# Joining two programs of an eight-stage kernel into one, with semaphores cleared midway and turns in other banks

### What does this kernel compute?

```python
x = L0_attn_x                                     # [16, 256, 256]
x = _layernorm(x + _L0_attn_ref(x, ...))          # a0: 16 heads, one shared K and V
x = _layernorm(x + _L0_ffn_ref(x, ...))           # f0: Hadamard transforms, silu
x = _layernorm(x + _L1_attn_ref(x, ...))          # a1: 16 heads of 16, rope, causal
x = _layernorm(x + _L1_ffn_ref(x, ...))           # f1: ternary weights, silu
x = _layernorm(x + _L2_attn_ref(x, ...))          # a2: latents; every token's own 16 heads attend to each other
x = _layernorm(x + _L2_ffn_ref(x, ...))           # f2: ternary weights, sigmoid
x = _layernorm(x + _L3_attn_ref(x, ...))          # a3: 32 heads of 8, 8 key heads, rope
x = _layernorm(x + _L3_ffn_ref(x, ...))           # f3: weights looked up in a table of 16, silu
```

### What was edited?

The two programs become one, under one `with` block. All semaphores belong to one pool that is cleared once, with one barrier, at the end. A new stage `recycle` has GpSimd clear the semaphores of `a0`, `fold`, `prep` and `f0` during `f1`, whose numbers the later stages take again; every engine waits for that clear before its first step of `a2`. The first steps of `a2` are brought in among the last steps of `f1`.

```diff
+class Semaphores:
+    def __init__(self, nc, ctx):
+        self.nc, self.handles = nc, []
+        ctx.callback(self.clear)
...
+    def clear(self):
+
+        self.nc.clear_and_free_semaphores(self.handles)
+        self.nc.all_engine_barrier()
...
-    def clear_semaphores(self):
-
-        self.nc.clear_and_free_semaphores(self.sems)
-        self.nc.all_engine_barrier()
...
+def into_tokens(order, ffn, count, tokens, recycle):
+
+
+    bring(order, recycle, [("cleared", 0)], (ffn, "down", count - 4))
+    bring(order, tokens, [("set_up", 0), ("turn_x", 0)], (recycle, "cleared", 0))
+    bring(order, tokens, [("x_split", 0)], (ffn, "down", count - 3))
+    bring(order, tokens, [("bias_residual", 0), ("latents", 0)], (ffn, "measure", 1))
+    bring(order, tokens, [("project", 0), ("rotate", 0)], (tokens, "latents", 0))
...
+        def cleared(_):
+            eng.wait_ge(recycled, 1)
...
+            for sem, value in passed:
+                pool.wait_ge(sem, value)
+            pool.sem_clear(range(min(numbers), max(numbers) + 1)).then_inc(recycled, 1)
...
+        early = [sem for memory in (mem, fold_mem, prep, f0_mem) for sem in memory.sems]
+        recycled = m.sem("recycled")
+        recycle = recycle_stage(early, (a1.leaves[2], a1.leaves[4], (f1_ternary.done, f1_ternary.count)), recycled)
+        pool.release(early)
...
-            perform(nc, (start, a0, fold, f0, a1, f1), order)
...
+        order += in_order(recycle, a2, f2, a3, f3)
+        bring(order, recycle, [("clear", 0)], (f1, "hidden", 4))
+        into_tokens(order, f1, 16, a2, recycle)
...
-            from_heads(order, a3, f3, ("values", 15), ("values", 15), ("divide", 6))
-            perform(nc, (a2, f2, a3, f3), order)
+        from_heads(order, a3, f3, ("values", 15), ("values", 15), ("unstack", 7))
+        perform(nc, (start, a0, fold, f0, a1, f1, recycle, a2, f2, a3, f3), order)
```

```diff
-    leaves = {n: (h32_ready, SLOTS) for n in range(BANKS)}
+    leaves = {n: (h32_ready, SLOTS - BANKS + n + 1) for n in range(BANKS)}
...
-    UNSTACK, DIVIDE = (5, 6) if PER_GROUP == 2 else (7, 9)
+    UNSTACK, DIVIDE, TURNS_AT = (6, 7, 0) if causal else (5, 6, PER_GROUP // 2)
...
-        if at == 0 and 0 < g < GROUPS - 1:
+        if at == TURNS_AT and 0 < g < GROUPS - 1:
...
+    early_home_numbers = [3, 7, 4, 5] if causal else [7, 4, 5]
+    home_numbers = {"max": 7, "q": 7, "k": 3 if causal else 7, "unstack": 3 if causal else 7}
...
+        if causal:
+            scores = bank(2)[:, 0:TOK] if t == 0 else bank(p % 2)
+        else:
+            scores = pS[p % 2][:, t]
...
-            for t, (_, start, end) in enumerate(spans):
-                last = pe.matmul(of_tile(pS[p % 2], t), qT[:, s, b, t * P:(t + 1) * P], two_alone(s, kb, first)[:, :, start:end],
+            for t, (_, start, end) in reversed(list(enumerate(spans))):
+                if causal and t == 0 and p > 0:
+
+                    pe.wait_ge(first_tile_read, p)
+                last = pe.matmul(of_tile(p, t), qT[:, s, b, t * P:(t + 1) * P], two_alone(s, kb, first)[:, :, start:end],
                                  start=True, stop=not causal, skip_group_check=True)
...
-                    last = dve.tensor_reduce(to[:, t], of_tile(pS[p % 2], t), AX.X, ALU.max, negate=True)
-                last.then_inc(max_ready, 1)
+                    dve.tensor_reduce(to[:, t], of_tile(p, t), AX.X, ALU.max, negate=True).then_inc((first_tile_read, max_ready)[t], 1)
...
-            pool.wait_ge(*handed_over[0])
+            pool.wait_ge(*handed_over[3])
```

More of the change, by code:

```diff
@@ L56, in over_sequences, with take, release, __init__ @@
         body(b, b % 2, b == 0, b == SEQS - 1)
+class Semaphores:
+    def __init__(self, nc, ctx):
+        self.nc, self.handles = nc, []
+        ctx.callback(self.clear)
+    def take(self, name):
+        self.handles.append(self.nc.alloc_semaphore(name))
+        return self.handles[-1]
+    def release(self, handles):
+        for handle in handles:
+            self.handles.remove(handle)
+            self.nc.release_semaphore(handle)
+    def clear(self):
+        self.nc.clear_and_free_semaphores(self.handles)
+        self.nc.all_engine_barrier()
 class Memory:
-    def __init__(self, nc, ctx, name, room=None):
-        self.nc, self.ctx, self.name, self.room, self.sems = nc, ctx, name, room, []
+    def __init__(self, nc, ctx, name, room=None, pool=None):
+        self.nc, self.ctx, self.name, self.room, self.pool, self.sems = nc, ctx, name, room, pool, []
     def sb(self, name, shape, dt=F32):
@@ L1220, in heads_stage @@
     TURN_OUT, OUT = (pS[0][:, 0], pV), (pS[0][:, 1], pT)
[L1222 removed]
+    set_up, first_tile_read = m_.sem("set_up"), m_.sem("first_tile_read")
     sides_ready, v_ready, v_copied = m_.sem("sides_ready"), m_.sem("v_ready"), m_.sem("v_copied")
@@ L1233, in heads_stage, with place @@
     sides_bank = [pST[:, 0], pST[:, 1], pV, pV]
[L1234 to L1237, removed]
+    bank_of, waits_of, left = {}, {}, {}
+    def place(step, k, n):
+        early_turn = step == "turn" and n < sum(len(turns_of(g)) for g in range(AHEAD))
+        if early_turn:
+            number = early_home_numbers[n % len(early_home_numbers)]
+        else:
+            number = home_numbers[k[0] if step == "turn" else "unstack"]
+        waits = left.get(number)
+        if waits is None:
+            waits = {4: [(turned_parts, 2)], 5: [(turned_parts, 4)]}.get(number, [handed_over[3]] if number == 3 and 3 in handed_over else [])
+        return number, waits
+    early_home_numbers = [3, 7, 4, 5] if causal else [7, 4, 5]
+    home_numbers = {"max": 7, "q": 7, "k": 3 if causal else 7, "unstack": 3 if causal else 7}
     for step, k in schedule:
         if step == "turn":
[L1240 to L1245, removed]
-        elif step == "unstack":
[L1247 to L1254, removed]
+            number, waits = place(step, k, turn_count[k] - 1)
+            bank_of[k], waits_of[k] = bank(number), waits
+            left[number] = [(turn_copied, turn_count[k])] + ([(k_copied, k_order.index(k) + 1)] if k[0] == "k" else [])
+        elif step == "unstack":
+            number, waits = place(step, k, None)
+            bank_of[k], waits_of[k] = bank(number), waits
+            left[number] = [(o_ready, k + 1)]
     def by_tile(bank):
@@ L1262, in halves, with of_tile @@
         return bank.rearrange("p (a q) -> p a q", a=2)
-    def of_tile(banks, t):
-        keys = spans[t][2] - spans[t][1]
-        return banks[:, t, 0:2 * keys].rearrange("p (j q) -> p j q", j=2)
+    def of_tile(p, t):
+        if causal:
+            scores = bank(2)[:, 0:TOK] if t == 0 else bank(p % 2)
+        else:
+            scores = pS[p % 2][:, t]
+        return scores.rearrange("p (j q) -> p j q", j=2)
     def slots_of(pad, s, t):
@@ L1322, in turn @@
             which, s, i = k
[L1323 to L1326, removed]
+            for taken in waits_of[k]:
+                pe.wait_ge(*taken)
             if which == "max":
@@ L1333, in turn @@
             pad = f32(k_pad if which == "k" else q_pad)
-            bank = by_tile(turn_bank[k])
+            bank = by_tile(bank_of[k])
             for b in range(2):
@@ L1354, in scores @@
             if p < 2:
-                for taken in (2 * p, 2 * p + 1):
+                for taken in (0, 1, 2) if causal else (2 * p, 2 * p + 1):
                     if taken in handed_over:
@@ L1359, in scores @@
                 pe.wait_ge(max_ready, p - 1)
-            for t, (_, start, end) in enumerate(spans):
-                last = pe.matmul(of_tile(pS[p % 2], t), qT[:, s, b, t * P:(t + 1) * P], two_alone(s, kb, first)[:, :, start:end],
+            for t, (_, start, end) in reversed(list(enumerate(spans))):
+                if causal and t == 0 and p > 0:
+                    pe.wait_ge(first_tile_read, p)
+                last = pe.matmul(of_tile(p, t), qT[:, s, b, t * P:(t + 1) * P], two_alone(s, kb, first)[:, :, start:end],
                                  start=True, stop=not causal, skip_group_check=True)
-            if causal:
-                for t in range(TILES):
-                    last = add_mask(of_tile(pS[p % 2], t)[:, :, t * P:(t + 1) * P], consts["mask_qk"])
+                if causal:
+                    last = add_mask(of_tile(p, t)[:, :, t * P:(t + 1) * P], consts["mask_qk"])
             last.then_inc(scores_ready, 1)
@@ L1411, in unstack @@
         def unstack(n):
-            pe.wait_ge(*unstack_before[n])
-            pe.wait_ge(k_copied, n_k_before[n])
+            for taken in waits_of[n]:
+                pe.wait_ge(*taken)
             pe.wait_ge(quads_copied, n + 1)
-            bank = by_tile(pT)
+            bank = by_tile(bank_of[n])
             for half in range(2):
@@ L1475, in turn @@
             if which != "k":
-                nc.scalar.copy(qT[:, s, 2 * i:2 * i + 2].rearrange("p b q -> p (b q)"), turn_bank[k]).then_inc(turn_copied, 1)
```

(149 more changed lines are left out.)

132 lines of the change are left out of this document (4 added, 128 removed).

### Where does the old version spend its time?

How to read it: one execution, slowest core, us unless ns; L and a number is a source line. 1 busy time by engine, 2 the same in 40 slices (tenths; PEclk the granted TensorE clock), 3 DMA queues, 4 the chain that set the end, 5 groups by cost and what they waited for, 6 DMA issues and landing times. The chain is left out here.

```text
span 640.1 us, 9386 instructions; the slowest of 8 cores (636.4 to 640.1 us)
## 1 busy us (share of the span) xinstructions
PE 491.7 (77%) x3418; PEld 415.0 (65%) x3418; DVE 443.7 (69%) x783; ACT 297.9 (47%) x535; POOL 176.4 (28%) x167
## 2 busy tenths in 40 slices
PE   3779999886999765566788739896678578888793
PEld 2679998885799644444567737775677454544693
DVE  3778899986578867565737838999746785664453
ACT  3555565563377444666847621000033256667431
POOL 0222133955023615213411127455001310000001
PEclk9999999997999957787879967899788698999998
DMA  8498410000011200212002110010000100200000
GB/s 230 137 264 172 113 50 2 13 14 25 1 36 59 79 12 17 75 49 67 26 13 63 50 50 1 25 51 25 1 22 22 51 1 25 75 1 1 0 2 34
DMA packets 12429, 31.24 MB, mean 49 GB/s; under 512 B 2400, under 2 KB 4832, under 8 KB 12000
## 3 DMA queue, kind: packets, MB, share of 16 engines
q1 hardware_dynamic: 10560, 25.27, 14.4%
q0 software_dynamic: 1536, 4.72, 2.1%
q10 hardware_dynamic: 288, 0.66, 0.4%
HBM read 27.75 MB, written 2.88 MB: 48 GB/s over the span
## 5 line engine op out<-in xcount | busy, mean ns | idle before, releaser
L567 POOL TENSOR_SCALAR all_lut_bit<-all_lut_buffers 128x384 uint8<-128x384 bf16 (+1 forms) x36 | 44.5, 1235 | 119.5 <-DVE all_lut_buffers L546 86.1
L524 ACT ACTIVATE all_lut_buffers<-all_lut_low_bit,all_lut,all_lut_steps 128x384 f32<-128x384 bf16 x96 | 66.3, 704 | 10.2 <-DVE all_lut_buffers L546 10.1
L546 DVE COPY_PREDICATED all_lut_buffers<-all_lut_bit,all_lut_buffers 128x384 f32<-128x384 uint8 x84 | 65.0, 775 | 2.7 <-ACT all_lut_buffers L524 1.4
L692 POOL TENSOR_TENSOR all_rstd<-all_mean_var,all_eps 128x2 f32<-128x2 f32 x16 | 3.3, 206 | 214.8 <-DVE all_mean_var L682 214.6
L1492 ACT ACTIVATE a_probs<-banks 128x1024 f32<-128x1024 f32 (+1 forms) x48 | 45.9, 956 | 24.7 <-PE banks L1379 14.3
L1576 DVE TENSOR_REDUCE a_q_pad<-banks 128x4 f32<-128x1024 f32 x32 | 38.5, 1222 | 18.8 <-PE banks L1361 18.5
L832 PE MATMUL banks<-all_xT,f_act 128*128 128x256 f32 x280 | 45.1, 293 | 3.4 <-DVE all_xT L742 3.4
L1337 PE MATMUL banks<-all_ident,a_q_pad 128*128 128x128 f32 x128 | 24.3, 325 | 28.5 <-ACT a_kT L1483 14.7
L832 PE MATMUL banks<-all_xT,f_mul 128*128 128x256 f32 x280 | 43.3, 286 | 0.0
L832 PEld LDWEIGHTS banks<-all_xT,f_act 128*128 128x128 f32 x280 | 38.3, 195 | 4.7 <-DVE all_xT L742 4.4
L1337 PEld LDWEIGHTS banks<-all_ident,a_q_pad 128*128 128x128 f32 x128 | 17.5, 165 | 34.6 <-ACT a_kT L1483 16.4
(11 more groups left out here) (230 smaller groups left out, 1282.6 us busy)
## 6 DMA issues: line engine op xcount, KB each, us to landing
all_shared<-in_a_q SPq DMA_DIRECT2D x4, 512.0 KB, 9.9
a__26112_54<-in_a_out SPq DMA_DIRECT2D x3, 512.0 KB, 13.8
all_shared<-in_f_act SPq DMA_DIRECT2D x1, 1024.0 KB, 7.1
all_shared<-in_f_mul SPq DMA_DIRECT2D x1, 1024.0 KB, 10.2
all_shared<-in_f_down SPq DMA_DIRECT2D x1, 1024.0 KB, 12.7
a__26112_54<-in_f_act SPq DMA_DIRECT2D x2, 512.0 KB, 7.6
a__26112_54<-in_f_mul SPq DMA_DIRECT2D x2, 512.0 KB, 8.1
a__26112_54<-in_f_down SPq DMA_DIRECT2D x2, 512.0 KB, 5.9
```

What stands on the lines that cost most here:

```text
L524: self.nc.scalar.activation(self.leaf(c, v), self.low_bit[:, c % 2], ACT.Identity, scale=self.steps[:, v:v + 1], bias=self.lut[:, 2 * v:2 ...
L546: dve.copy_predicated(to, self.bit[:, c % 2, 3 - bit], of).then_inc(self.merged, 1)
L567: pool.tensor_scalar(to, of, self.THRESHOLDS[k], None, ALU.is_ge).then_inc(self.compared, 1)
```

### How long did it take before?

| | |
|---|---|
| time, median of 3 | 644.77 us |
| profiled execution, its own time | 641.95 us |
| profiled execution, span of the slowest core | 640.1 us |
| TensorE busy | 491.7 us (77%) |
| VectorE busy | 443.7 us (69%) |
| ScalarE busy | 297.9 us (47%) |
| GpSimd busy | 176.4 us (28%) |
| TensorE in the chain that ended last | 20% of the span |

### What did the forecast say?

The kernel was taken as a chain of eight dependent stages, where idle time between stages counts in full. Terms 7.5 + 3 + 4 + 2 = 16.5 us off 644.77 gave about 628.3 us, between 620 and 636.

### Faster or slower?

Run time went down by 5.6%.

The changed kernel takes 608.24 us (median of four runs, 606.61 to 609.50) against 644.15 us for the kernel before: a ratio of 0.944, with a 95% interval from 0.9412 to 0.9469. That is 36 us less, where 16.5 us less was forecast.

The account below looks back on a forecast made before the run.

Parts of the forecast that it names:

- One bank for turns and unstacking: Inside the second attention: separate banks remove waits of about 0.5 us each for some eight groups, 4 us.
- The joint of the two programs: From second feed-forward's last normalisation to third attention's first product: without clears and barrier, product starts 7.5 us earlier.
- The end: After the last stage, 634.0 to 640.1: one clear in place of six saves about 3 of 6.1 us.
- The fourth attention: In the fourth attention: earlier unstacking saves 2 us.
- The way to the other side: Second attention: first tile's one score bank costs 1.2 us for 16 pairs, GpSimd's clear delays; near 647 us; slower 0.06.

### Why was the prediction wrong?

It forecast the right direction and named the right four places, but less than half of the size: 16.5 us for 36. "Stretch" here is the time from the last layernorm of one stage to the first layernorm of the next, as a median of the eight cores where no core is named.

*One bank for turns and unstacking.* In the second attention one PSUM bank served the turns of keys and queries and the unstacking one after another, and the prediction put the waits that separate banks remove at "about 0.5 us each for some eight groups: 4 us". This is the step that failed: 26 us of the gain lie there, and the separate banks are the main cause of the outcome. With the key turns and unstacking put back into the one bank of the query turns, in their old slots, the changed kernel took 630.9 us, and with the banks separate and the same old slots 612.4 us: some 18.5 us for the banks by themselves. With the rewritten code of the second and fourth attention alone put into the kernel before, the fourth in its old slots, it took 615.8 us, from 644.3. Three things were missed. The waits were read from one group, where they were 0.88 and 0.83 us, and even these make 13.7 us over eight groups; no reason was given for 0.5. That group was one of the mild ones: five of the eight query turns waited 3.2 to 4.4 us, and summed over the stage, on core 7, TensorE's waits ahead of turns and unstacking were 29.0 us and fell to 4.1. And a TensorE that waits less was granted more clock: 0.87 for 0.76 in this stretch on core 7, which made the same 436 matmuls 10.1 us shorter.

*Why the waits were long.* The kernel lets the next turn into a bank when the last reader of the one before is done, and the key's copy is split between ScalarE and VectorE, which had table look-up work of a later stage in the same queues: once VectorE's half came 3.6 us after the key had been turned, behind 2.73 us of look-up. With that work taken away from beside the stage, in both kernels, the change shortened the second attention's stretch by 14.5 us instead of 27.3 (core 7). The Trainium skill, "PSUM — Partial Sum Buffer", section "Engine vs sequencer instructions", says that ScalarE's, VectorE's and GpSimd's queues are strictly first in, first out, and that matmuls start in program order; the trace agrees, as that copy came behind the look-up though its key lay ready, and the query's turn and the scores behind it stood 4.36 us for it.

*The joint of the two programs.* 7.5 us were forecast from removing the barriers and moving the third attention's first steps, those of the first sequence, ahead; 4.9 us came (17.3 to 12.4 us from the last residual add to the first product on core 7). The 4.9 us in which no engine did anything are gone. The term that was mis-sized here is how far the last normalisation is pushed back, put at 0.7 us: GpSimd had its root ready at 348.89 and VectorE began to normalise at 351.93, 3.0 us later, since the rotation brought ahead of it first had to wait 3.12 us for the projection.

*The end.* About 3 us were forecast from one clear in place of six, and 1.7 us came: from the last normalisation to the end it is 4.1 us where it was 5.8. The final store moves its data in these stretches too, until 636.3 before and 602.0 after, so the six clears and barriers had at most 3.8 us of them, and one still has up to 2.3.

*The fourth attention.* 2 us were forecast from its new slots, and its stretch is 4.8 us shorter, for the most part by luck: with that rewritten code in the kernel before and the fourth's slots left old, it was already 3.4 us shorter. There a turn waits only for the last user of its own bank and no longer for every key copied so far, and a wait of 2.00 us ahead of its first query turns is gone. That leaves about 1.4 us for the slots and whatever else the full change does there.

*The way to the other side.* One bank for the first tile's scores in the second attention was to cost 1.2 us for each of 16 pairs. The wait is there, 5.6 us in four waits on core 7, but it did not cost on balance: with the scores so placed, and turns and unstacking in one bank, the second attention's stretch was still 3.9 us shorter than before. GpSimd's clear of the early semaphores held nothing up that shows: the third attention's first turn ran at 341.00, among the feed-forward's last matmuls.

### What carries over to other kernels?

Sum the waits by who waited and for whom over a whole stage before pricing a change in it: here one group of eight showed 0.9 us a wait, where five others had over 3. The one PSUM bank through which several kinds of turns passed in sequence held TensorE to the slower of the two queues that emptied it, so give each kind its own bank, with its own wait, where work of other stages fills those queues. And steps moved ahead of a layernorm should not wait for anything on the engine that is to normalise: here that pushed the normalisation back by 3 us.

### What was not expected of the hardware?

In both kernels the second attention has TensorE wait 5.8 us for one normalisation, and the trace after shows VectorE slow beside a clear of `a_kT` on GpSimd:

```profile
222.62 5.13 DVE L720 TENSOR_SCALAR all_x_all<-all_z,all_mean_var,all_rstd 128x256 f32<-128x256 f32 x2
...
224.10 3.50 POOL L1653 MEMSET a_kT<- 128x4096 f32 x1
```

The same two operations take 0.73 us elsewhere (599.42 to 600.15 on this core); here they end at 227.75, just behind the clear (227.60). The fourth attention of the kernel before shows the same: 4.70 us, up to 503.99, beside a clear that ended at 503.53. The Trainium skill, "SBUF — State Buffer", section "Terms", says under "shared port pair" that VectorE and GpSimd share a pair of ports which one holds for a whole instruction while the other blocks; the trace fits that, and no run here moved the clear to test it.
